# Where VectorE takes one unit's candidate lists and when it signals its masks, in a top-64 attention on one core

**Trace summary.** One profiled execution on the slowest core, in us unless ns is written; L12 is line 12 of the kernel. 1 busy time (PEld: TensorE's weight loads), 2 busy tenths in 40 slices (PEclk: granted clock), 3 DMA queues, 4 the chain that ended last, 5 costly groups with the idle time before them and its releaser, 6 DMA issues. The chain is left out here.

```text
span 2715.9 us, 34880 instructions
## 1 busy us (share of the span) xinstructions
PE 2206.3 (81%) x10182; PEld 1299.0 (48%) x10182; DVE 2204.6 (81%) x9006; ACT 1574.5 (58%) x2342; POOL 570.0 (21%) x427
## 2 busy tenths in 40 slices
PE   6599646677777758888888989899895799988997
PEld 3566434334444424444454445555553455545665
DVE  1512599999999989899999888998998999998445
ACT  1121234455666636767777777777774788875222
POOL 0000002222223213222222233223231131422000
PEclk9599666789889979999999999999998899989999
DMA  2000000000000000000000000000000000002000
GB/s 66 1 0 0 16 1 1 1 1 1 1 1 1 1 0 1 1 1 1 1 1 1 1 1 1 1 1 1 1 1 1 1 1 1 1 3 69 1 1 16
DMA packets 18068, 13.64 MB, mean 5 GB/s; under 512 B 6972, under 2 KB 15814, under 8 KB 17862
## 3 DMA queue, kind: packets, MB, share of 16 engines
q1 hardware_dynamic: 13824, 8.92, 1.2%
q10 hardware_dynamic: 4038, 2.37, 0.3%
HBM read 9.19 MB, written 2.10 MB: 4 GB/s over the span
## 5 line engine op out<-in xcount | busy, mean ns | idle before, releaser
L903 PE MATMUL bank<-hT,qT 128*128 128x512 f32 (+3 forms) x1280 | 581.7, 591 | 205.8 <-ACT R L580 120.6
L1238 DVE MAX8 cand<-R 128x8 f32<-128x12 f32 (+15 forms) x4096 | 685.8, 220 | 5.7 <-ACT R L580 3.7
L935 PE MATMUL bank<-WP,Y 128*128 128x512 f32 x1088 | 588.7, 635 | 0.5 <-ACT WP L637 0.2
L447 POOL TENSOR_TENSOR X<-R,X 128x144 f32<-128x144 f32 (+15 forms) x64 | 168.2, 2628 | 1875.7 <-ACT X L623 1875.7
L919 PE MATMUL bank<-ident,R 128*128 128x128 f32 x2176 | 440.8, 286 | 49.3 <-ACT WP L637 34.7
L903 PEld LDWEIGHTS bank<-hT,qT 128*128 128x128 f32 x1280 | 240.7, 207 | 468.2 <-issue 192.3
L630 ACT ACTIVATE R<-R,negm 128x144 f32<-128x144 f32 (+15 forms) x256 | 309.7, 1212 | 181.6 <-DVE F L1309 181.6
L920 PE MATMUL bank<-nidentb,F 128*128 128x128 bf16 x2176 | 407.4, 223 | 0.0
L919 PEld LDWEIGHTS bank<-ident,R 128*128 128x128 f32 x2176 | 313.8, 144 | 194.6 <-issue 80.9
L637 ACT ACTIVATE WP<-bank 128x512 f32<-128x512 f32 x544 | 317.9, 593 | 95.8 <-PE bank L920 84.6
L580 ACT ACTIVATE R<-bank 128x1024 f32<-128x1024 f32 (+7 forms) x384 | 290.9, 772 | 127.9 <-PE bank L903 70.2
(11 more groups left out here) (243 smaller groups left out, 2714.7 us busy)
## 6 DMA issues: line engine op xcount, KB each, us to landing
R<-in_L_attn_Wkv ACTq DMA_DIRECT2D x2, 512.0 KB, 7.9
out<-X SPq DMA_DIRECT2D x1, 1024.0 KB, 5.1
R<-in_L_ffn_gate_w SPq DMA_DIRECT2D x1, 1024.0 KB, 7.0
R<-in_L_ffn_up_w SPq DMA_DIRECT2D x1, 1024.0 KB, 9.6
out<-X SPq DMA_DIRECT2D x4, 256.0 KB, 2.3
R<-in_L_attn_Wq ACTq DMA_DIRECT2D x1, 512.0 KB, 6.2
WP<-in_L_attn_Wo ACTq DMA_DIRECT2D x1, 512.0 KB, 11.0
R<-in_L_ffn_wi SPq DMA_DIRECT2D x1, 256.0 KB
```

The costliest lines, as they stand in the source:

```text
L447: pool.tensor_tensor(OV[i - 2][:, 0:n], S[:, k % NS, i, 0:n], OV[i - 2][:, 0:n], ALU.subtract)\
L903: last = pe.matmul(to, qT[:, k % 2, i, :], hT[:, a:b], start=True, stop=b < n, skip_group_check=True)
L935: pe.matmul(bank[6], Y[:, j, :], PT[:, (blocks_before(k) + j) % 4, :], start=(j == 0), stop=(j == k // 4))\
L1238: mark(dve.max(cand[:, :, c, i], lists(S[:, k % NS, i, 0:n], n, c)))
```

**Timings so far.**

| what | before |
|---|---|
| median of 3 runs | 2712.11 us |
| profiled execution, its own time | 2717.66 us |
| span of its trace | 2715.9 us |
| PE busy | 2206.3 us (81%) |
| DVE (VectorE) busy | 2204.6 us (81%) |
| ACT (ScalarE) busy | 1574.5 us (58%) |
| POOL (GpSimd) busy | 570.0 us (21%) |

**Computes.**

```python
dots = jnp.einsum('bhid,bhjd->bhij', q, k) * SCALE        # 16 memory columns come first
dots = jnp.einsum('bhij,hk->bkij', dots, pre_proj)
dots = jnp.where(causal, NEG_INF, dots)
topk_vals = jax.lax.top_k(dots, K)[0]                     # K = 64
thresh = topk_vals[..., -1:]
dots = jnp.where(dots < thresh, NEG_INF, dots)
attn = jax.nn.softmax(dots, axis=-1)
out = jnp.einsum('bhij,bhjd->bhid', attn, v)
```

**Change tried.**

`pivots` (all its lists) stays as it is. Behind it, the four units are finished in the order 0, 3, 2, 1 where they were finished in the order 0, 1, 3, 2; units 3 and 2 are those whose rows GpSimd prepares. The 16 lists of the third unit of the next group are taken in one piece behind unit 0, where they were spread over the judgement in `threshold`. The four masks stand in those places of the judgement now, ahead of the branch; `settle` writes the mask of a doubtful unit again. One signal, behind the branch, releases ScalarE's four exponents, where each mask released its own.

```diff
             def exponent(k, i):
                 n = wide(k // 4)
-                act.wait_ge(s_lose, GU * k + i + 1)
+                act.wait_ge(s_lose, k + 1)
...
             def below(k, i):
-                u, n = GU * k + (0, 1, 3, 2)[i], wide(k // 4)
+                u, n = GU * k + (0, 3, 2, 1)[i], wide(k // 4)
...
             def mask(k, i):
                 n = wide(k // 4)
-                dve.tensor_scalar(F[:, i, 0:n], S[:, k % NS, i, 0:n], thr[:, i:i + 1], 4.0, ALU.is_lt, ALU.mult)\
-                    .then_inc(s_lose, 1)
+                mark(dve.tensor_scalar(F[:, i, 0:n], S[:, k % NS, i, 0:n], thr[:, i:i + 1], 4.0, ALU.is_lt, ALU.mult))
...
                         dve.tensor_copy(thr[:, bass.ds(i, 1)], eight[:, 7:8])
+                        dve.tensor_scalar(F[:, :, :].rearrange("p i n -> p (i n)")[:, bass.ds(i * WIDE, n)], row, eight[:, 7:8],
+                                          4.0, ALU.is_lt, ALU.mult)
...
                 judged = done[0]
-                list_step(k + 1, 2 * CH, 4)
+                if k:
+
+                    dve.wait_ge(s_tfill, turned(k - 1))
+                mask(k, 0)
                 dve.wait_ge(s_dve, judged)
                 mark(dve.tensor_reduce(doubts[:, 0, 0:1], doubt[:, :], AX.X, ALU.max))
                 judged = done[0]
-                list_step(k + 1, 2 * CH + 4, 4)
+                mask(k, 1)
                 dve.wait_ge(s_dve, judged)
                 mark(dve.transpose(doubts[:, 1, :], doubts[:, 0, :]))
                 judged = done[0]
-                list_step(k + 1, 2 * CH + 8, 4)
+                mask(k, 2)
                 dve.wait_ge(s_dve, judged)
                 mark(dve.tensor_reduce(flag[:, 0:1], doubts[0:1, 1, :], AX.X, ALU.max))
                 judged = done[0]
-                list_step(k + 1, 2 * CH + 12, 4)
+                mask(k, 3)
                 dve.wait_ge(s_dve, judged)
                 doubtful = dve.value_load(flag[0:1, 0:1], min_val=0, max_val=1)
                 with dve.If(doubtful != 0):
                     settle(k)
-                if k:
-
-                    dve.wait_ge(s_tfill, turned(k - 1))
-                for i in range(GU):
-                    mask(k, i)
+                dve.wait_ge(s_dve, done[0])
+                dve.sem_inc(s_lose, 1)
...
                 below(p, 0)
                 if p >= 2:
                     weigh_heads(p - 2)
-                for i in (1, 3, 2):
+                list_step(p + 1, 2 * CH, CH)
+                for i in (3, 2, 1):
                     below(p, i)
                 threshold(p)
```

**Effect.** The kernel now needs 1.4% less time.

The changed kernel took 2673.34 us, the median of 4 runs (2671.34 to 2676.88), beside 2712.35 us for the kernel before in the same comparison: a ratio of 0.9859, with a 95% interval from 0.9842 to 0.9876, so 39 us faster. The profiled execution took 2676.88 us. TensorE's mean granted clock was 0.904 to 0.910 in these runs and 0.901 to 0.911 in the runs of the kernel before that were taken beside the experiments, so the clock does not explain the gain.

A forecast was written before the change was run, and what follows sets the result against it. It took VectorE as nearly always busy through the attention, with ScalarE and TensorE limiting the gain in wide groups. 30 narrow groups at 1.2 us and 30 wide at 0.7 us made 57 us: 2655 us, between 2610 and 2708.

The forecast's parts named there:

- gains nearly its whole wait for the counts: VectorE's wait for ScalarE's counts ahead of the tie test, filled by 16 lists: at most 100.8 us gained.
- ScalarE's loop lets wide groups have only about 0.7 us of it: Wide groups, where ScalarE and TensorE are in the same loop: 30 groups gain 0.7 us each.
- the price: ScalarE's first exponent waits for all four masks and the branch: about 9 us behind the counts' end, instead of 8.0.
- 0.5 us for the group shown: ScalarE had waited only 1.41 us for the next cut, so its loop shortens about 0.5 us a group, not 3.
- the single signal is what holds ScalarE: Behind the branch, one signal holds the exponents and with them the drains that TensorE's next scores wait for.
- The route to a slower kernel: Single signal lengthens wide groups by 1.5 us, eating the narrow ones' gain: about 2725 us; slower given 0.13.
- narrow groups gain nearly their whole wait: Narrow tiles, where ScalarE and TensorE have room: nearly the whole wait comes off, 30 groups at 1.2 us.
- the comparison could return up to 1.1 us a group in wide tiles: Second unit's comparison, 2.77 us beside GpSimd's subtraction, starts some 7 us later: possibly up to 1.1 us a group.

**Why the prediction was right in direction and too large in size.**

The main cause of the measured gain is the 16 lists put ahead of VectorE's wait for the counts. Moved with nothing else changed, they took 19 us off the kernel (2695.0 us, where the kernel before took 2714.1 beside it). With the masks in the judgement under one signal, but the old order of the units, it was 32 us (2681.6 against 2714.0); with the new order, but the masks behind the branch, 45 us (2668.9 against 2714.0); the whole change took off 39 (2673.3 against 2712.4). The new order without the lists made the kernel slower, 2727.8 us. The lists need one of the other two parts to bring so much. Moved alone they leave the steps of the judgement empty, and they push unit 1's comparison further into GpSimd's second subtraction: its sum over the run grew from 137.5 to 171.5 us. The masks fill the steps; the order puts the comparison behind the subtraction, which brings its sum to 95.7 us for 29 us more of idle time at GpSimd's rows. No run had the masks in the judgement and the lists left behind the wait, so what the masks do without the lists is not shown.

Below, narrow groups are the first 32, with rows up to 1040 long, and wide groups the others; the two groups that settle a doubtful unit, one of each kind, are counted apart.

Step by step:

- That VectorE, its work unchanged, gains nearly its whole wait for the counts: half right. The idle time there fell from 101.9 to 53.2 us in sum, but 57 us of new idle time stand ahead of the rows from GpSimd (4.4 to 61.5 us), for which the prediction had no term. What fell in sum was VectorE's busy time, by 53.8 us for the same operations.
- That ScalarE's loop lets wide groups have only about 0.7 us of it: right in size, in part by luck. The 23 wide groups up to the second that settles shortened from 874.6 to 856.9 us and the 7 behind it from 306.4 to 303.7: 20.4 us over 30 groups, 0.68 each. That something other than VectorE's own work limits them shows in the old order of the units, where unit 1's comparison stays slow and the 23 groups take 854.5 us all the same. In the tile looked at ahead, ScalarE's wait of 1.41 us for the next cut is gone, and it starts late instead. But the price was put in the wrong place. The prediction had the first exponent come about 9 us behind the start of the tie test (VectorE's first operation behind the counts) instead of 8.0; it came after 7.7 in that group. What ScalarE's loop pays stands ahead of that: between the excess and the end of the counts it waits for TensorE for 2.1 us a group, where it was 1.2 (averages of the 23). The prediction had also worked out 0.5 us for the group shown and put 0.7 into its sum without a reason.
- That the single signal is what holds ScalarE: shown. With the settling left out, a signal from each mask took 2550.3 us and one signal behind the branch 2590.3 us; the 23 wide groups differ by 39.8 us, 1.7 us each, and the narrow ones hardly (737.3 and 734.0). The route to a slower kernel, held to cost 1.5 us a wide group, was thus real (by its own terms it gives 2721 us, and not 2725); it did not win because the lists with the order shorten the same groups by 36.7 us (874.6 to 837.9), of which the masks with their one signal give back 19.0.
- That narrow groups gain nearly their whole wait, 30 times 1.2 us: this is the term that was mis-sized. The 31 narrow groups gained 23.2 us, 0.75 each. They had only 19.1 us of idle time at the counts to lose, 0.6 each, and lost 13.3 of it. About as much, 12.5 us, came from a place that the prediction did not look at: the tie test and the three small operations behind it took 33.5 us in these groups before and 21.0 after. Before, they met GpSimd's work on the heads' outputs, which it adds up; the tie test took 0.38 us on average in the 23 groups where an operation of GpSimd overlapped it and 0.16 in the other 8. Now most of them start when GpSimd is through. To keep these gains takes the masks in the judgement: with the lists and the new order but the masks behind the branch, the narrow groups took 759.1 us, only 5.6 less than before, in large part because the idle time ahead of the masks grew from 17.8 to 30.1 us.
- That the comparison could return up to 1.1 us a group in wide tiles: it did (137.5 to 96.1 us in sum), but the time went into the wait for GpSimd's rows.
- The end was left out of the sum. Behind the last cut the kernel takes 282.6 us where it took 277.2. The three kernels with one signal lie between 282.6 and 283.9 there and the others between 276.6 and 278.4, so the last group's late exponents cost about 5 us with nothing to hide them.

The terms close: 23.2 and 20.4 us, 3.1 from the two groups that settle, less 5.4 at the end, make 41.3 us; the spans of the two traces differ by 41.1.

Still open is what keeps the wide groups from shortening further with a signal from each mask: from 1500 to 1800 us TensorE is busy for 285.8 and VectorE for 284.6 of 300 us there, and no run told these two apart. Of the 83 us that leaving out the settling gave, the traces find 70 in the two groups that settle. Most of the rest, 7.5 us in the narrow groups and 4.9 us ahead of the first cut, where none of the edits acts (that stretch takes from 342.2 to 349.9 us in the eight traces), was not traced to a cause.

**What to carry to other kernels.**

Work that fills one wait can be worth more ahead of another: ask which wait ends last, and what its releaser then does. Before one signal replaces several, look at what each of them starts; here the first of four exponents waited for the fourth mask and the branch, and with the settling left out that cost 40 us. When work moves, look at what it will then run beside: four operations of about 0.16 us gained nearly as much in the narrow groups (12.5 us) as the wait that was to be filled (13.3). And take a mean wait to the stages before multiplying: narrow and wide groups of the same loop had quite different ones.

**What the runs showed of the hardware.**

VectorE's comparison with two inputs in SBUF and GpSimd's subtraction take turns more than they share. In rows of 1424 the comparison took 1.70 us by itself and 2.77 us when it started during the first subtraction, 1.50 us of it behind that one's end; the second subtraction, which started meanwhile, then took 4.62 us instead of 3.23. In rows of 2064 with the lists alone it took up to 5.59 us instead of 2.37. VectorE's eight-largest operation, with one input, took 1.65 us in rows of 1424 with GpSimd busy beside it and without. The Trainium skill, "SBUF — State Buffer", section "Who interferes with whom", has a VectorE instruction with two SBUF inputs contend with a GpSimd instruction that reads SBUF, and one with a single input, outside the two-port modes, not contend; for these two operations the traces agree.

Settling a doubtful unit is rare and dear here: two groups of 64 settle, and they took 140.1 us, against 70.0 us where settling is left out.
